# Last batch of a Perceiver layer: ten homes for the split probabilities, FFN weights summed inside the loop, the other batch's 1/sum three slots later

### Which function is being tuned?

```python
def weight_quant(w):
    scale = 1.0 / jnp.clip(jnp.mean(jnp.abs(w)), EPS, None)
    return jnp.clip(jnp.round(w * scale), -1.0, 1.0) / scale
...
x = x + xattn(_layernorm(x), ctx_1024, Wq, Wk, Wv, Wo, bo)     # (16, 64, 256), ctx (16, 1601, 256)
x = x + attn(_layernorm(x), ...)
x = x + ffn(_layernorm(x), w_gate, w_up, w_down)               # square(relu(g)) * u, 256 -> 1024 -> 256
```

### Which lines change?

In the last batch the split probabilities no longer go through the four slots in turn: tiles 1 to 6 and 10 to 12 are put where the transposed context (`ct_hi`, `ct_lo`) was, which no score reads any more, and tiles 0 and 7 to 9 stay in the four old slots, so ten homes serve thirteen tiles. The absolute sums of the FFN weights leave the last pair: each loop pass loads one sixth (512 KB) of the three weights into the place of `up8` and sums it on DVE in the odd batch, slot 7; the last pair still loads the weights, and does not sum them. The matmul that adds the partial sums over the partitions moves from slot 11 to slot 1 of the last batch, the scale arithmetic on DVE from the last slot to slot 3. In the last batch the splitting of the second half of the other batch's accumulator and the reciprocal of its sum move from slot 3 to slot 6. The key masks are made in batch 1 and not in the last pair.

```diff
                 heads[:, :, PW:2 * PW].bitcast(BF16)]
+        w_part = up8[:, :].bitcast(F32)
         bias_qkv = sb("bias_qkv", [P, 3, KD])
...
         ones = sides[:, P:2 * P].bitcast(F32)
-        w_abs = sb("w_abs", [P, 3, 2])
+        w_abs = sb("w_abs", [P, 6])
         w_sum = sb("w_sum", [P, 3])
...
             return i % 3 if i < 2 * NT - 8 else (i - (2 * NT - 8)) % 4
+
+        ct_home = [[c[:, :, :].rearrange("p k m -> p (k m)")[:, i * NQ:(i + 1) * NQ] for i in range(6)] for c in (ct_hi, ct_lo)]
+
+        def ends(b):
+            return isinstance(b, int) and b == NB - 1
+
+        def in_context(t):
+            return 1 <= t <= 6 or t >= 10
+
+        def parts(b, par, t):
+            if not ends(b):
+                return pt_hi[:, home(par, t), :], pt_lo[:, home(par, t), :]
+            if in_context(t):
+                i = t - 1 if t <= 6 else t - 10
+                return ct_home[0][i], ct_home[1][i]
+            i = 3 if t == 0 else t - 7
+            return pt_hi[:, i, :], pt_lo[:, i, :]
 
...
                 sp.dma_start(bias_qkv[:, m, :], a[name]).then_inc(ld_b, 16)
-            with sp.Fori(0, NB // 2 - 1) as i:
-                for par in (0, 1):
-                    batch(i * 2 + par, True, True)
+            batch(0, True, True)
+            batch(1, True, True)
+            with sp.Fori(0, PAIRS - 2) as i:
+                sp.wait_ge(wabs_ok, i + 1)
+                sp.dma_start(w_part, a["w_ffn"][i, :, :]).then_inc(ld_part, 16)
+                batch(i * 2 + 2, True, True)
+                batch(i * 2 + 3, True, True)
             def load_square(n, *pairs):
...
 
-            def load_ffn(n, name):
-                k = a[name].shape[0] // P
-                sp.dma_start(w_raw[n].rearrange("p (k n) -> p k n", k=k),
-                             a[name].rearrange("(k p) n -> p k n", p=P)).then_inc(ld_f[n], 16)
-
-            def ffn(n, name):
+            def load_ffn(n):
                 sp.wait_ge(pv_ok, (NB - 2) * NT + 4 * (n + 1))
                 sp.wait_ge(added, (NB - 2) * NA + 4 * n + 3)
-                load_ffn(n, name)
+                sp.dma_start(w_raw[n].rearrange("p (h c) -> p h c", h=2),
+                             a["w_ffn"][2 * n:2 * n + 2, :, :].rearrange("h p c -> p h c")).then_inc(ld_f[n], 16)
 
...
             load_n(NB - 2, 3)
-            ffn(0, "w_gate")
+            load_ffn(0)
             next_n(NB - 2, 0)
             next_n(NB - 2, 1)
-            ffn(1, "w_up")
+            load_ffn(1)
             next_n(NB - 2, 2)
...
             load_n(NB - 1, 3)
-            ffn(2, "w_down")
+            load_ffn(2)
             sp.wait_ge(n_lo_ok, NB * NG)
...
             def split_p(b, par, t):
-                n, at = cols(t), home(par, t)
+                n = cols(t)
+                hi, lo = parts(b, par, t)
                 pool.wait_ge(pt_hi_ok, b * NT + (t + 1))
-                pool.tensor_tensor(pt_lo[0:n, at, :], prob[0:n, par, t, :], pt_hi[0:n, at, :].bitcast(F32),
+                pool.tensor_tensor(lo[0:n, :], prob[0:n, par, t, :], hi[0:n, :].bitcast(F32),
                                    ALU.subtract).then_inc(pt_lo_ok, 1)
...
                 act.wait_ge(exp_ok, b * NT + (t + 1))
-                if not (starts(b) and t < 3):
+                if ends(b):
+                    if 1 <= t <= 6:
+                        act.wait_ge(score_ok, NB * NT)
+                    elif t == 0:
+                        act.wait_ge(pv_ok, b * NT - 2)
+                    else:
+                        act.wait_ge(pv_ok, b * NT if t <= 9 else b * NT + (t - 8))
+                elif not (starts(b) and t < 3):
                     act.wait_ge(pv_ok, b * NT + (t - 2))
-                act.activation(pt_hi[0:n, home(par, t), :], prob[0:n, par, t, :], ACT.Copy).then_inc(pt_hi_ok, 1)
+                act.activation(parts(b, par, t)[0][0:n, :], prob[0:n, par, t, :], ACT.Copy).then_inc(pt_hi_ok, 1)
 
...
                         split_p(b + 1, 1 - par, t + 2 - NT)
-                    if t in (0, 3) and not starts(b):
-                        split_acc(b - 1, 1 - par, t // 3)
+                    if t in (0, 3 if more_n else 6) and not starts(b):
+                        split_acc(b - 1, 1 - par, 0 if t == 0 else 1)
                     if t == NT - 1:
...
                 act.wait_ge(wscale_ok, 1)
+                act.wait_ge(ld_f[n], 16)
                 act.activation(w_raw[n], w_raw[n], ACT.Copy, bias=ROUND, scale=w_scale[:, n:n + 1]).then_inc(wround_ok, 1)
...
 
-            W_SUM_AT = {7: (0, 0), 8: (0, 1), 12: (1, 0), NT + 1: (1, 1), NT + 4: (2, 0), NT + 7: (2, 1)}
-
             def key_masks():
...
                             split_qp(pair + 1, x, y, bank(i)).then_inc(bank_free, 1)
-                    if t == 3 and not starts(b):
+                    if t == (3 if more_n else 6) and not starts(b):
                         split_acc(b - 1, 1 - par, 1)
...
                         split_sum(b - 1, 1 - par)
-                    if t == 3 and not starts(b):
+                    if t == (3 if more_n else 6) and not starts(b):
                         invert(b - 1, 1 - par, acc_ps[2 - 2 * par])
...
                         take_heads(pair - 1, t - 5, loop_pair[t - 5])
-                    if last and NT * par + t in W_SUM_AT:
-                        n, half = W_SUM_AT[NT * par + t]
-                        dve.wait_ge(ld_f[n], 16)
-                        dve.tensor_reduce(w_abs[:, n, half:half + 1], w_raw[n][:, half * F:(half + 1) * F], AX.X,
-                                          ALU.add, apply_absolute_value=True).then_inc(wabs_ok, 1)
-                    if last and par == 0 and t == 4:
+                    if isinstance(b, int) and b == 1 and t == 4:
+                        dve.memset(w_abs[:, :], 0.0).then_inc(wabs_ok, 1)
                         key_masks()
+                    if par == 1 and t == 7 and not isinstance(pair, int):
+                        dve.wait_ge(ld_part, pair * 16)
+                        dve.tensor_reduce(w_abs[:, bass.ds(pair - 1, 1)], w_part, AX.X, ALU.add,
+                                          apply_absolute_value=True).then_inc(wabs_ok, 1)
                     if not more_n:
-                        if t == 8:
-                            dve.wait_ge(bo_ok, 1)
-                            add_cross(0, y_first)
-                            statistics(0, "1", 0, x_a)
-                        if t == 10:
-                            normalise_rows(0, "1", 0, x_a, xn_a)
-                        if t == NT - 1:
+                        if t == 3:
                             dve.wait_ge(wsum_ok, 1)
...
                             dve.reciprocal(w_scale[:, :], w_mean[:, :]).then_inc(wscale_ok, 1)
+                        if t == 8:
+                            dve.wait_ge(bo_ok, 1)
+                            add_cross(0, y_first)
+                            statistics(0, "1", 0, x_a)
+                        if t == 10:
+                            normalise_rows(0, "1", 0, x_a, xn_a)
 
...
 
-                h, n = home(par, t), cols(t)
+                n = cols(t)
+                p_hi, p_lo = parts(b, par, t)
                 for g, (lo, hi) in enumerate(GR):
...
                 for k in range(KD):
-                    for i, (c_n, p_t) in enumerate(((cn_hi, pt_hi), (cn_hi, pt_lo), (cn_lo, pt_hi))):
-                        last = pe.matmul(acc_ps[2 * par + k][:, :], c_n[0:n, t, k * P:(k + 1) * P], p_t[0:n, h, :],
+                    for i, (c_n, p_t) in enumerate(((cn_hi, p_hi), (cn_hi, p_lo), (cn_lo, p_hi))):
+                        last = pe.matmul(acc_ps[2 * par + k][:, :], c_n[0:n, t, k * P:(k + 1) * P], p_t[0:n, :],
                                          start=(t == 0 and i == 0), stop=(t == NT - 1 and i == 2), skip_group_check=True)
...
                         pv(b, par, t)
+                    if not more_n and t == 1:
+                        pe.wait_ge(bank_free, used(pair, 9))
+                        pe.wait_ge(wabs_ok, PAIRS - 1)
+                        pe.wait_ge(masks_ok, 3)
+                        pe.matmul(score_ps[0][:, 0:6], ones[:, :], w_abs[:, :], start=True, stop=True
+                                  ).then_inc(wsum_ok, 1)
                     if not more_n and t == 7:
+                        pe.wait_ge(wtotal_ok, 1)
                         cross_out(0, y_first)
...
                         turn_x(0, x_first)
-                        pe.wait_ge(wabs_ok, 6)
-                        pe.wait_ge(masks_ok, 3)
-                        pe.matmul(score_ps[0][:, 0:6], ones[:, :], w_abs[:, :, :], start=True, stop=True
-                                  ).then_inc(wsum_ok, 1)
 
...
         "aBo": arr("L0_attn_bo"),
-        "w_gate": arr("L0_ffn_w_gate").T,
-        "w_up": arr("L0_ffn_w_up").T,
-        "w_down": arr("L0_ffn_w_down").T,
+        "w_ffn": np.stack([w.T.reshape(-1, 128, w.shape[0]).transpose(1, 0, 2).reshape(128, 2, -1).transpose(1, 0, 2)
```

(4 more changed lines are left out.)

### Where does the old version spend its time?

How to read it: one execution, slowest core, us unless ns; L and a number is a source line. 1 busy time by engine, 2 the same in 40 slices (tenths; PEclk the granted TensorE clock), 3 DMA queues, 4 the chain that set the end, 5 groups by cost and what they waited for, 6 DMA issues and landing times.

```text
span 852.7 us, 14097 instructions
## 1 busy us (share of the span) xinstructions
PE 803.8 (94%) x4354; PEld 644.3 (76%) x4354; DVE 601.3 (71%) x1008; ACT 584.7 (69%) x961; POOL 536.7 (63%) x384
## 2 busy tenths in 40 slices
PE   6999999999999999999999999999999798798885
PEld 5767778877887787878787878787888577586673
DVE  5447776777777776767676867677779878855655
ACT  3658686867777787777777777777876656644532
POOL 3478787968796878678878777787776850110100
PEclk9999999999999999999999999999999999887958
DMA  5332222323231314041313231322224210000000
GB/s 204 118 90 78 78 78 78 87 69 102 54 110 61 109 51 125 29 126 52 102 52 102 57 100 53 101 77 77 77 78 148 78 31 2 2 12 2 13 1 25
DMA packets 51248, 61.54 MB, mean 72 GB/s; under 512 B 6912, under 2 KB 37904, under 8 KB 51216
## 3 DMA queue, kind: packets, MB, share of 16 engines
q1 hardware_dynamic: 51216, 61.13, 23.8%
HBM read 60.07 MB, written 1.05 MB: 72 GB/s over the span
## 4 chain that ended last, share of the span: by engine, by line
PE 74%; issue 11%; DVE 6%; POOL 5%; ACT 2%; DMA 1%; POOLq 0%; DVEq 0%; ACTq 0%
PE low L1273 30%; PE high L1303 27%; PE low L1260 3%; PE low L1332 2%; POOL pt_lo L464 2%; PE high L1324 2%; PE low L1547 1%; POOL cn_lo L458 1%; PE low L1289 1%; PE high L1313 1%; POOL ct_lo L451 1%; PE high L1572 1%; PE high L1584 1%; DVE qp_lo L901 1%; DVE row_top L868 1%
## 5 line engine op out<-in xcount | busy, mean ns | idle before, releaser
L464 POOL TENSOR_TENSOR pt_lo<-prob,pt_hi 128x512 fp32r<-128x512 f32 (+1 forms) x208 | 270.2, 1300 | 138.2 <-ACT pt_hi L605 137.6
L862 DVE TENSOR_TENSOR top<-low,top 128x512 f32<-128x512 f32 (+1 forms) x176 | 121.2, 688 | 118.9 <-ACT prob L593 117.1
L593 ACT ACTIVATE prob<-low 128x512 f32<-128x512 f32 x192 | 114.7, 597 | 130.3 <-PE low L1273 129.8
L1303 PE MATMUL high<-pt_hi,cn_hi 128*128 128x512 f32 (+1 forms) x416 | 167.1, 402 | 4.6 <-POOL pt_lo L464 4.6
L1303 PE MATMUL high<-pt_hi,cn_lo 128*128 128x512 f32 (+1 forms) x416 | 163.3, 393 | 0.0
L1303 PE MATMUL high<-pt_lo,cn_hi 128*128 128x512 f32 (+1 forms) x416 | 163.3, 392 | 0.0
L875 DVE TENSOR_TENSOR prob<-prob,low 128x512 f32<-128x512 f32 (+1 forms) x208 | 140.8, 677 | 1.6 <-PE low L1289 1.5
L605 ACT ACTIVATE pt_hi<-prob 128x512 fp32r<-128x512 f32 (+1 forms) x208 | 131.5, 632 | 14.1 <-PE high L1303 5.2
L1273 PE MATMUL low<-qp_hi,ct_hi 128*128 128x512 f32 (+1 forms) x416 | 134.8, 405 | 3.6 <-DVE qp_lo L901 3.4
L598 ACT ACTIVATE prob<-prob 128x512 f32<-128x512 f32 (+1 forms) x208 | 129.9, 624 | 10.6 <-DVE prob L875 10.5
L1273 PE MATMUL low<-qp_hi,ct_lo 128*128 128x512 f32 (+1 forms) x416 | 130.8, 396 | 0.0
(11 more groups left out here) (192 smaller groups left out, 1044.6 us busy)
## 6 DMA issues: line engine op xcount, KB each, us to landing
raw_t<-in_ctx_t SPq DMA_DIRECT2D x48, 512.0 KB, 3.7
raw_n<-in_ctx_nat SPq DMA_DIRECT2D x48, 512.0 KB, 3.8
raw_t<-in_ctx_t SPq DMA_DIRECT2D x16, 65.0 KB, 2.0
raw_n<-in_ctx_nat SPq DMA_DIRECT2D x16, 65.0 KB
prob<-in_w_gate SPq DMA_DIRECT2D x1, 1024.0 KB, 4.8
prob<-in_w_up SPq DMA_DIRECT2D x1, 1024.0 KB, 4.7
prob<-in_w_down SPq DMA_DIRECT2D x1, 1024.0 KB, 5.7
out<-xs SPq DMA_DIRECT2D x8, 128.0 KB, 1.7
```

The lines of the kernel that those rows point to most:

```text
L464: pool.tensor_tensor(pt_lo[0:n, at, :], prob[0:n, par, t, :], pt_hi[0:n, at, :].bitcast(F32), ALU.subtract).then_inc(pt_lo_ok, 1)
L593: act.activation(prob[0:n, par, u, :], from_[0:n, :], ACT.Copy).then_inc(raw_ok, 1)
L862: dve.tensor_tensor(top[0:n, :], from_[0:n, :], prob[0:n, par, 0, :] if u == 1 else top[0:n, :], ALU.max).then_inc(bank_free, 1)
L1303: last = pe.matmul(acc_ps[2 * par + k][:, :], c_n[0:n, t, k * P:(k + 1) * P], p_t[0:n, h, :], start=(t == 0 and i == 0), stop=(t == NT - 1 ...
```

### How fast was the old version?

| what | value |
|---|---|
| time, median of 3 runs | 853.38 us (851.41 to 857.71) |
| profiled execution | 854.43 us, span 852.7 us, mean granted PE clock 0.970 |
| PE, DVE, ACT, POOL busy | 803.8, 601.3, 584.7, 536.7 us |
| granted PE clock, 668.9 to 680.0 us | 0.85 |
| PE busy, 668.9 to 680.0 and 680.0 to 700.0 us | 9.10 of 11.10, 16.45 of 20.00 us |
| DVE busy, 680.0 to 700.0 us | 17.75 of 20.00 us |
| six matmuls of one `pv` tile in the chain (L1303) | 1.38 us |
| one low part of the probabilities on POOL (L464) | 1.30 us |
| two projections of `cross_out` in the last batch (L1332), start to next start | 3.3 us |
| busy share of the DMA engines, 540 to 620 us | 0.28 |
| one low part of four context tiles on POOL (L458), in the last batch | 2.4 us |

### What was expected?

PE should never stop, but stops 7.4 us in the last pair; less about 3.9 left is 3.5 us, plus 1.7 us of clock and 0.8 us from DVE: 6 us. Predicted 847.4 us, 842.5 to 852.5.

### Did it help?

Faster: a run takes 1.0% less time than it did.

The comparison of 20 executions each gives a ratio of 0.9895 (95% interval 0.9863 to 0.9927), faster by 1.05%. The ratio counts, of a kernel's executions, only those within 1.5% of its fastest one, so it has to be read with its executions: of the 20 of the changed kernel three took 841.25, 842.51 and 850.55 us, with a mean granted clock of 0.990, 0.990 and 0.976, and these three alone make the ratio; the other 17 took 854.20 to 856.96 us, with a clock of 0.959 to 0.972, so that the median of all is 854.9 us against 853.7 us before. The profiled execution is one of the 17. Before, all 20 lay between 851.41 and 857.71 us.

What follows compares the result with a forecast made beforehand.

Steps and rivals of the forecast that it cites:

- The last pair: In the last pair: PE's waits fall from 7.4 us to about 3.9 us; with clock and DVE gains, 6 us saved.
- The row maximum: Last pair: without two weight sums of 1.20 us ahead of it on DVE, it comes 1.2 us earlier.
- The wait at tile 1: Last batch: PE's stop of 2.06 us for low parts from POOL shrinks to about 1 us.
- The wait near tile 6: Last batch: PE's waits near tiles 6 and 7 shrink to about 1.5 us together, POOL's work remaining.
- The clock: Last pair: granted clock of 0.85 over 11 us behind the second stop costs about 1.7 us, which is given back.
- a freer DVE at the tail's start: Tail's start: DVE without four further sums starts the first steps some 0.8 us earlier; the tail keeps its length.
- The homes for probabilities: Last batch: with ten homes ACT's 2.15 us wait for a slot goes; POOL, with about 22 us of work, remains.
- The loop: Loop: the added sum costs PE little, its waits on DVE being 3.0 and 1.1 us in 510 us; DMA has room.
- The forecast's way to a slower kernel: Loop: six sums hold row maximum or score bank, 7.2 us, plus clock, 10 us; 864.8 us; slower by over 1% 0.06.

### Why was the prediction right in its number and wrong in its sum?

The main cause of the outcome: the change gains 4.3 us in the last pair and loses 6.7 us in batch 1, to which the key masks were moved. So 17 of 20 executions were no faster than before (854.2 to 857.0 us against a median of 853.7 us), and the changed kernel run again took 857.01 us, ratio 1.0041 [1.0019, 1.0062]. The ratio of 0.9895 comes from three executions whose mean granted clock was 0.976 to 0.990, and none of them was profiled. That it was the masks is shown twice: with them alone moved in the kernel before, it took 858.43 us against 853.2 us; with them alone put back in the changed kernel, 850.13 us against 853.2 us before, and PE came out of batch 1 at the old time.

**The last pair: forecast 6 us, measured 4.3 us.** The forecast took PE's waits there from 7.4 to 3.9 us, and they fell to 3.6 us. Its parts were off both ways. The row maximum came 1.3 us earlier, as forecast. The wait at tile 1 was to shrink from 2.06 to 1 us and stayed at 2.04 us: ahead of that tile POOL splits four context tiles (2.4 us) and then its low part, and PE, which now arrives earlier too, meets the same work. The wait near tile 6 was to leave 1.5 us with its neighbour and is gone. The clock was to give back 1.7 us. It did not: the stop at tile 1 was left, the clock fell behind it as before, and 670 to 700 us has a granted clock of 0.94 before and after. It would have given little even at full. From the last row maximum to the tail's first projection the variant with the masks put back took 32.25 us with a clock of 0.95, and the variants with useless DVE work in batch 1 and with another instruction for the masks, in both of which the clock stayed at 1.00 there, took 32.45 and 31.52 us. What is left of the 4.3 us behind the 3.8 us of waits is 0.5 us, for the 0.8 us forecast from a freer DVE at the tail's start.

**The homes for probabilities: right in the main.** The forecast was that ACT's wait for a slot goes and POOL then sets the pace. In the changed kernel ACT's wait is gone; POOL holds PE up at tile 1 alone (2.04 us), and not near tiles 6 and 7. With four slots and the rest of the change kept, but for the masks, PE waited 1.66 us for POOL near tile 6 and 1.42 us for the normalised rows, and the tail began 2.9 us later, counted from the first row maximum; the time was 851.59 us against 850.13 us with ten homes and the masks put back likewise, a difference that is not clear of the spread of the executions.

**The loop: right.** The six sums of 1.21 us and their loads were to cost PE little; from 110 to 640 us its waits on DVE for the query parts and the row maximum are 3.0 and 1.3 us, where they were 3.0 and 1.4 us, and with the masks put back the third row maximum is spread at 129.59 us against 129.54 us before, and the one before last at 621.81 us against 621.74 us.

**The step that failed: the masks were not priced.** The sum went from the last pair to the loop and passed over the pair ahead of it. The masks' move costs a stop of 3.65 us and half clock behind it, in all 6.7 us. In the last pair the same instructions took 2.3 us of DVE, from 647.9 to 650.2 us, and PE did not wait; that they were cheap there was no measure of their price in batch 1, where PE has less slack: 2.2 us of DVE work at that place, by another instruction or by useless sums, already stopped PE for 1.6 to 1.7 us. The forecast's way to a slower kernel had the mechanism, DVE late with a score bank, the stop and then the clock, but put it on the six sums in the loop; it was one occurrence of a longer stop.

**Why the masks are dear in batch 1.** The two multiplications of 128x2 elements end at about 119.2 and 121.3 us, where POOL's two running subtractions end (119.16 and 121.28 us); in the last pair one of them met a POOL instruction and the pair took 1.32 us. With tensor_tensor instead, the first still ended with POOL's, and the pair took 1.24 us. The Trainium skill, GPSIMD Engine Reference, § 1 Specifications, lists the SBUF interfaces of POOL as shared with VectorE, with contention for instructions in a 2-port mode or with two SBUF inputs. The trace agrees for the tensor_tensor, which has two SBUF inputs, at its first instruction (1.17 us) and not at its second (0.15 us, at the start of a POOL instruction of 2.19 us); why that one did not wait is not settled. In which mode the tensor_scalar ran, no row shows.

**The number was met for a reason that the forecast did not have.** 847.4 us was forecast, and 0.9895 of 853.7 us is 844.7 us, but no mechanism of the forecast brings the kernel there, and its median of 854.9 us lies outside the forecast's 842.5 to 852.5 us: the hit is luck. At 1.05% the ratio is also just past the band within 1% that the forecast thought likelier (0.73, against 0.21 for more), and its interval, 0.7 to 1.4%, lies on both sides of that line. In the one variant profiled at such a time it was the tail that brought it there. With a tensor_tensor for the masks' two multiplications, still in batch 1, the kernel took 844.44 us. The tail, with the same code, took 154.4 us in the changed kernel's profile and 144.8 us in that variant's, where the clock was at full from 740 to 800 us (0.80 in the changed kernel). Of the executions, all four of the tensor_tensor variant took 842 to 847 us, of the changed kernel three of 25 took less than 854 us. With two useless DVE sums in batch 1, on top of the variant with the masks put back, three of ten took 842 to 846 us, where none of five had been under 849.66 us; that difference may be chance. So variants whose tails have the same code differ in how often the clock stays up in the tail, and which of their differences decides it is not shown. It is not alone the time at which the tail begins: that was 695.28 us in the tensor_tensor variant and 695.00 us with four slots, and the tails took 144.8 and 151.5 us. That the tail's position against the steps of the clock gate decides it is argued and not tested. The Trainium skill, TensorE: Matmul & The Clock Gate, § What's actually happening, says that the gate's phase at the start of a kernel differs from run to run and changes how many matmuls run at half clock. The trace agrees for the start: the two profiles of the changed kernel have a granted clock of 1.00 and 0.84 over their first 20 us. Whether the same makes one kernel take 841.25 to 856.96 us, no run shows.

### What carries over to other kernels?

Price every instruction that a change moves, in the place to which it moves: which engine runs beside it there, and how much slack the bank behind it has. A tiny DVE instruction on SBUF operands can last as long as the POOL instruction beside it; 128x2 elements took up to 2.2 us, and 0.22 us with POOL idle. Where a tail runs at a mixed clock, judge a change of under 1% by the distribution of all its executions and by the times at which fixed points of the trace are passed, not by one ratio.

### What did the runs show of the hardware?

- A DVE tensor_scalar of 128x2 elements took 1.18 and 2.21 us, each to the end of the POOL instruction running beside it, and 0.22 us with POOL idle; a tensor_tensor of the same size took 1.17 us once, to the end of the POOL instruction, and then 0.15 us. A DVE sum of 128x1024 took 1.21 us beside the same POOL instructions.
- A PE stop of 3.65 us was followed by 3.4 us at half clock in one kernel and by 6.8 us in another (granted clock 0.92 and 0.84 from 118 to 140 us); stops of 1.59 and 1.69 us at the same place were followed by none (1.00).
- A stop of 2.0 us in the last batch was followed by 3.4 us at half clock with the masks put back (0.94 from 670 to 700 us), and by none, with the same stop, in the run with tensor_tensor and in the one with the useless sums (1.00).
- The tail, all but the same code in every kernel, took from 144.8 to 154.7 us in eight profiles, with the granted clock between 740 and 800 us at 1.00 in the shortest and at 0.80 or 0.81 in the changed kernel and the one before.
